# Who writes the two halves of the hidden state in the first stage: VectorE or GpSimd

**Profiler page.** The page is one execution under the profiler, slowest core; times in us unless marked ns, Lnnn a source line. Parts: engine busy times, 40 slices in busy tenths (PEclk is TensorE's granted clock), DMA queues, the critical chain, the costliest instruction groups (busy, mean ns, idle before and its releaser), DMA issues.

```text
span 451.4 us, 6027 instructions
## 1 busy us (share of the span) xinstructions
PE 422.5 (94%) x2012; PEld 325.6 (72%) x2012; DVE 350.4 (78%) x789; ACT 308.9 (68%) x569; POOL 84.8 (19%) x159
## 2 busy tenths in 40 slices
PE   6899999997999999999999999999989994996994
PEld 4788888876878878999998887778756651443662
DVE  3359998898787779696877666999969984885884
ACT  3476667767768567675858555637789995880676
POOL 8000000000000000000000000228657720003783
PEclk9999999999999999999999999999999996998998
DMA  7311111200000000000000000011022300000355
GB/s 219 126 48 36 36 48 46 71 0 1 0 2 1 0 1 0 1 1 0 1 0 2 0 1 1 0 48 46 1 64 78 93 2 0 0 0 1 94 142 139
DMA packets 27144, 15.28 MB, mean 34 GB/s; under 512 B 1155, under 2 KB 26666, under 8 KB 27114
## 3 DMA queue, kind: packets, MB, share of 16 engines
q1 hardware_dynamic: 26306, 13.05, 10.0%
q0 software_dynamic: 736, 1.84, 1.2%
q10 hardware_dynamic: 72, 0.02, 0.0%
HBM read 10.70 MB, written 4.19 MB: 33 GB/s over the span
## 4 chain that ended last, share of the span: by engine, by line
PE 70%; DVE 13%; ACT 12%; issue 3%; POOL 1%; DMA 1%; ACTq 0%; DVEq 0%; POOLq 0%
PE bank L553 8%; PE bank L554 8%; PE bank L555 8%; PE bank L881 6%; PE bank L565 5%; PE bank L567 5%; PE bank L566 5%; ACT hid L932 4%; PE bank L894 4%; ACT x L758 3%; PE bank L359 3%; PE bank L354 3%; PE bank L348 3%; PE bank L365 3%; PE bank L892 3%
## 5 line engine op out<-in xcount | busy, mean ns | idle before, releaser
L611 ACT ACTIVATE gate<-bank,gate_bias 128x512 f32<-128x512 f32 (+1 forms) x182 | 114.6, 668 | 51.1 <-PE bank L567 51.1
L802 POOL TENSOR_TENSOR h_sum<-H_hi,H_lo 128x512 f32<-128x512 f32 x16 | 21.3, 1338 | 282.5 <-DVE H_lo L673 273.2
L553 PE MATMUL bank<-H_hi,w_hi 128*128 128x512 f32 (+1 forms) x182 | 71.5, 393 | 2.1 <-DVE H_lo L502 1.3
L554 PE MATMUL bank<-H_lo,w_hi 128*128 128x512 f32 (+1 forms) x182 | 71.3, 392 | 0.0
L555 PE MATMUL bank<-H_hi,w_lo 128*128 128x512 f32 (+1 forms) x182 | 71.2, 391 | 0.0
L641 DVE TENSOR_TENSOR cell_in<-gate,gate 128x512 f32<-128x512 f32 (+1 forms) x32 | 21.5, 671 | 37.8 <-ACT gate L611 37.8
L565 PE MATMUL bank<-state_hi,w_hi 128*128 128x512 f32 (+1 forms) x128 | 49.1, 383 | 0.2 <-DVE state_lo L673 0.2
L567 PE MATMUL bank<-state_hi,w_lo 128*128 128x512 f32 (+1 forms) x128 | 48.8, 381 | 0.0
L566 PE MATMUL bank<-state_lo,w_hi 128*128 128x512 f32 (+1 forms) x128 | 48.8, 381 | 0.0
L617 ACT ACTIVATE cell_tanh<-cell 128x512 f32<-128x512 f32 (+1 forms) x50 | 30.5, 609 | 20.3 <-DVE cell L651 17.9
L553 PEld LDWEIGHTS bank<-H_hi,w_hi 128*128 128x128 f32 x182 | 34.3, 188 | 10.0 <-DVE H_lo L502 1.7
(11 more groups left out here) (138 smaller groups left out, 873.5 us busy)
## 6 DMA issues: line engine op xcount, KB each, us to landing
xs<-in_x_dram SPq DMA_DIRECT2D x16, 256.0 KB, 2.8
xr<-in_x_dram SPq DMA_DIRECT2D x16, 256.0 KB, 2.7
out_dram<-normed SPq DMA_DIRECT2D x16, 256.0 KB, 2.3
w_nat<-in_L_gnn_Wih_dram POOLq DMA_DIRECT2D x3, 256.0 KB, 4.7
w_nat<-in_L_gnn_Whh_dram POOLq DMA_DIRECT2D x3, 256.0 KB, 4.7
w_nat<-in_L_gnn_Wih_dram SPq DMA_DIRECT2D x1, 256.0 KB, 3.5
w_nat<-in_L_gnn_W_dram POOLq DMA_DIRECT2D x2, 128.0 KB, 2.8
wg<-in_L_gnn_Wg_dram SPq DMA_DIRECT2D x2, 64.0 KB
```

The lines of the kernel that those rows point to most:

```text
L553: nc.tensor.matmul(ps, w_hi[p - 1][0][:, g, :], in_hi, start=True, stop=False)
L554: nc.tensor.matmul(ps, w_hi[p - 1][0][:, g, :], in_lo, start=False, stop=False)
L611: nc.scalar.activation(gate[x][g][:, 0:n], gate_bank_of(x, g)[:, 0:n], FUNCS[g], bias=gate_bias[:, j:j + 1]).then_inc(gates_out[x], 1)
```

**Old kernel.**

- median of 3 runs: 454.1 us (453.4 to 455.41)
- profiled execution, its time and its span: 453.4 us, 451.4 us
- busy, TensorE (PE): 422.5 us, 94%
- busy, VectorE (DVE): 350.4 us, 78%
- busy, ScalarE (ACT): 308.9 us, 68%
- busy, GpSimd (POOL): 84.8 us, 19%

**Computes.**

```python
# first block, on x [64, 128, 128] with adj [128, 128]
h = relu(adj @ (x @ Wg0 + bg0))
h = relu(adj @ (h @ Wg1 + bg1))
for p in 1..4:                       # windows of p time steps, an LSTM over each
    last = lstm_last(Wih[p-1], Whh[p-1], bias[p-1], windows(h, p))
    h[:, p-1::p, :] = last           # only the last step of each window is replaced
x = layernorm(x + h)
# second block: A_hat @ x, linear, batchnorm, relu, linear, batchnorm
x = layernorm(x + block2(x, adj))
```

**Patch.** GpSimd waits for the state of each chunk, copies it to H_hi and writes the difference to H_lo; VectorE makes the state and goes on. The state has two buffers used in turn, and VectorE waits for GpSimd to be done with the one it overwrites. To make room, three small tiles of the last stage move to the space that the first stage's tiles leave. GpSimd's three memsets for the later stages now come behind the sixteen chunks.

```diff
-        GNN, LSTM_A, LSTM_B = 55 * KB, 32 * KB, 36 * KB
+        GNN, LSTM_A, LSTM_B = 57 * KB, 32 * KB, 36 * KB
...
-        p1_cell, p1_cell_tanh, p1_state = (gnn1.tile(n, [128, COLS]) for n in ("p1_cell", "p1_cell_tanh", "p1_state"))
+        p1_cell, p1_cell_tanh = (gnn1.tile(n, [128, COLS]) for n in ("p1_cell", "p1_cell_tanh"))
+        p1_state = [gnn1.tile(f"p1_state{k}", [128, COLS]) for k in range(SLOTS)]
...
@@ pool_gnn1
+            for c in range(CHUNKS):
+                here = slice(c * NB, (c + 1) * NB)
+                by_time = p1_state[c % SLOTS][:, :].rearrange("p (b t) -> p t b", b=NB)
+                pool.wait_ge(p1_state_made, c + 1)
+                nc.gpsimd.tensor_copy(H_hi[:, :, here], by_time).then_inc(p1_hi_out, 1)
+                pool.wait_ge(p1_hi_out, c + 1)
+                nc.gpsimd.tensor_tensor(H_lo[:, :, here], by_time, H_hi[:, :, here].bitcast(F32), ALU.subtract).then_inc(p1_out, 1)
...
@@ dve_gnn1, iteration
-                    nc.vector.tensor_tensor(p1_state[:, :], p1_gate[O][:, :], p1_cell_tanh[:, :], ALU.mult).then_inc(p1_state_made, 1)
-                    here = slice(lstm * NB, (lstm + 1) * NB)
-                    by_time = p1_state[:, :].rearrange("p (b t) -> p t b", b=NB)
-                    dve.wait_ge(p1_state_made, lstm + 1)
-                    nc.vector.tensor_copy(H_hi[:, :, here], by_time).then_inc(p1_hi_out, 1)
-                    dve.wait_ge(p1_hi_out, lstm + 1)
-                    nc.vector.tensor_tensor(H_lo[:, :, here], by_time, H_hi[:, :, here].bitcast(F32), ALU.subtract).then_inc(p1_out, 1)
+                    need(dve, p1_out, lstm + 1 - SLOTS)
+                    nc.vector.tensor_tensor(p1_state[lstm % SLOTS][:, :], p1_gate[O][:, :], p1_cell_tanh[:, :],
+                                            ALU.mult).then_inc(p1_state_made, 1)
```

More of the change, by code:

```diff
@@ L194, in build @@
         ones2 = whole.tile("ones2", [128, 128])
-        diag_scale, diag_shift = whole.tile("diag_scale", [128, D]), whole.tile("diag_shift", [128, D])
-        shift_all = whole.tile("shift_all", [128, 1, D])
+        diag_scale, diag_shift = gnn2.tile("diag_scale", [128, D]), gnn2.tile("diag_shift", [128, D])
+        shift_all = gnn2.tile("shift_all", [128, 1, D])
         bst = [whole.tile(f"bst{n}", [128, CHUNKS, 6]) for n in range(3)]
```

**Forecast.** The prediction took TensorE to bound the first stage's body, so only the drain could win: an estimated 0.5 us in each of the last two rounds, about 1.1 us in all, for 453.0 us, between 451.3 and 455.2 us.

**After the run.** Change in run time: +0.97%.

The changed kernel took 458.69 us (458.49 to 459.85, 4 runs) against 454.62 us before (453.40 to 455.41, 4 runs): a ratio of 1.0097, 95% interval 1.0067 to 1.0128. The profiled execution has a span of 456.7 us against 451.4 us.

What follows compares the result with a forecast made beforehand.

Steps and rivals of the forecast that it cites:

- the price of the cell: First stage, each round: VectorE's remaining operations, the cell among them, were put at 3.4 us beside GpSimd's work.
- TensorE bounds the body, so what VectorE gives up there wins nothing: First stage, 61 to 94 us: TensorE is always busy, so freeing 1.9 us of VectorE a chunk moves nothing.
- The drain wins 0.5 us a round once the two writes of H are off VectorE: First stage's drain, last two rounds: ScalarE becomes the bound, the tanh follows the third gate, an estimated 0.5 us each.
- the forecast gain of 1.1 us: First stage's drain: 0.5 us in each of the last two rounds, little in the two before, about 1.1 us.
- GpSimd needs about 2.7 us a chunk and fits in the round: First stage: GpSimd's two operations, an estimated 1.3 us each, fit in a 5.6 us round and the drain's 4.0 us.
- The way named to the slower side: First stage: VectorE stands still for GpSimd's 2.7 us, half a microsecond lost in about eleven rounds, 459 us; slower 0.08.

**Why the prediction missed.**

The main cause first. GpSimd's subtraction works on SBUF and holds up VectorE's cell product, as that product has both its inputs in SBUF: a cell of 0.68 us became one of 1.97 us. With one of those inputs left in PSUM, and nothing else changed but a wait that this needs, the cell took 0.69 us beside the same subtraction, and the kernel took 452.2 us in place of 458.7 us. Whether it is GpSimd's reading or its writing of SBUF that counts, no run here separates. The step that failed is the price of the cell: VectorE's remaining operations were given their old lengths beside a working GpSimd, and a hold was weighed only as an extreme.

- **TensorE bounds the body, so what VectorE gives up there wins nothing.** This held for the gain: with the cell's input in PSUM a round of the body took 5.63 us, as before. But that the move changes nothing there was false: the subtraction of one chunk and the cell of the next are both released by the same state, and start 0.11 us apart, so they collide once a round. The loop from state to state grew to 5.87 us, against the 5.62 us in which TensorE feeds it. From the first state to the twelfth 65.66 us passed, against 64.16 us before, a lag of 1.5 us, while TensorE still showed 32.99 of 33.00 us busy.
- **The drain wins 0.5 us a round once the two writes of H are off VectorE.** This took the tanh to follow the third gate, with a cell of its old length done by then. Three gates in a row take 1.85 us, not the 2.07 us (3 x 0.69) reckoned, so that even an unheld cell ends last: with the cell's input in PSUM, the tanh still waited 0.18 us for it. The chain is two gates, cell, tanh, state, and whatever holds the cell lengthens the round. The hold of about 1.3 us on the cell outweighs the gain of some 0.5 us: the last rounds took 4.79 and 4.72 us, not 4.00 and 3.88 us as before, let alone 3.5 us. From the twelfth state to the fifteenth, which releases the last gates, 14.64 us passed (96.74 to 111.38 us) against 12.13 us (96.46 to 108.59 us), 2.5 us lost. With the 1.5 us of the body that is 4.0 us up to the next stage's second inputs, which wait for those gates; the timed runs lost 4.07 us. Without the hold the forecast gain of 1.1 us is there: with the gate in PSUM the twelfth to the fifteenth state took 10.98 us, 1.15 us less than before, and the kernel ran 0.3% faster than before (95% interval 0.1 to 0.5%), 2.0 us by the medians. In its trace only 0.6 us of the gain reach the next stage's second inputs, which wait 1.0 us for the cell in that kernel; what the medians show beyond that is not explained.
- **GpSimd needs about 2.7 us a chunk and fits in the round.** Right: 1.09 us for the copy and 1.53 us for the subtraction, and TensorE waited for nothing of the last chunk's halves. Whether it fits was the wrong question. GpSimd was idle for more than half of each round of the body and still cost 4 us in all, because of when it worked. With its subtraction delayed until the next cell was made, the cells took 0.69 us, and the kernel 455.2 us; what stayed was in the drain, where the moved subtraction held up the state product instead, to as much as 1.84 us.
- **The way named to the slower side: the two engines hold each other up, 459 us. Slower by over 0.5% had a chance of 0.08.** The time came out right by luck, the picture was not right. It let VectorE stand still for all of GpSimd's 2.7 us and lose half a microsecond in each of eleven rounds of the body, and nothing in the drain; the traces show 1.5 us lost in the body and 2.5 us in the drain. One operation a round was held, and the operations that read PSUM passed beside GpSimd at 0.69 us. It was priced as an unlikely extreme where the code already held both sides: GpSimd's new operations work on SBUF, and the cell is a product of two tiles in SBUF, released by the same state as GpSimd's work.

The new place of the tiles and the second state buffer have no share that can be measured: with both, and VectorE making the two halves, the kernel took 454.7 us, beside 454.2 us for the kernel before (ratio 0.9991 to 1.0028).

The Trainium skill states the rule, on the page SBUF — State Buffer, in the section Who interferes with whom: "A DVE instruction with two SBUF inputs contends with a GpSimd instruction that reads SBUF". By the Trainium skill's Summary: rules for kernel authors, on the same page, the one of the two that issues second is blocked until the first has finished. The traces agree: the held cell ended 0.55 us after the subtraction, about the 0.60 us in which VectorE's operations follow one another when nothing holds them (65.42, 66.03 and 66.62 us), and with one input in PSUM it was not held.

**What to carry to other kernels.**

Before work is handed to an idle GpSimd, list VectorE's operations that read two SBUF operands, and see which of them the same event releases: GpSimd had time to spare here and still collided in every round, in phase. If one of them lies on the path, keep one of its operands in PSUM, or let GpSimd wait until it is done and see what it meets then. An operation that has grown longer with nothing in it changed, as the cell here, may hold a wait that no list of waits shows; look at what another engine ran beside it.

**What was unexpected.**

The wait counts as busy time. VectorE gave up 16 copies and 16 subtractions, about 29 us (16 x 1.8), but its busy time fell from 350.4 to 343.1 us only: the 16 cells, 15 of them held, took 30.3 us in place of 10.9 us, 19 us more, and two products of the next stage, shown below, were held as well.

GpSimd's copy, with one input, holds VectorE too, and GpSimd is held in its turn. At the end of the changed kernel's first stage, two of the next stage's products meet GpSimd's work on the last chunk. VectorE:

```profile
117.19 1.32 DVE L645 TENSOR_TENSOR cell<-gate,gate 128x512 f32<-128x512 f32 x1 [0.41 <-ACT gate L615]
118.93 1.56 DVE L645 TENSOR_TENSOR cell<-gate,gate 128x512 f32<-128x512 f32 x1 [0.41 <-ACT gate L615]
```

and GpSimd:

```profile
116.85 1.11 POOL L295 CAST H_hi<-p_state 128x512 fp32r<-128x512 f32 x1 [2.07 <-DVE p_state L505]
118.05 1.90 POOL L297 TENSOR_TENSOR H_lo<-p_state,H_hi 128x512 fp32r<-128x512 f32 x1
```

The product that starts inside the copy ends 0.55 us after it (118.51 against 117.96 us). The subtraction, released while that product runs, takes 1.90 us in place of 1.53 us, and the next product ends 0.54 us after it (120.49 against 119.95 us). In all these cases the one that came second waited.
